# One-hot tiles with the columns of nodes innermost, and a table of places expanded once

## The diff under test

The one-hot tile was laid out with the 8 columns of nodes outside and the 128 places innermost; now the places are outside and the 8 columns innermost, so that a column's 128 elements lie 16 bytes apart. The comparison on VectorE read the place of a node with step 0 along its innermost 128 elements; it now reads 8 places of nodes with step 1, repeated over the outer dimension, and a table `iotas` in which each of the 128 places stands eight times. GpSimd makes this table once, and the first `flag_group` waits for it too. The tables move within `g_bc` so that `iotas` (512 words) fits; it lies over the fp32 tables of `tri` and `iota`, which have been copied by then. ScalarE writes, and TensorE loads, the columns with the step of 16 bytes; their instructions are the same in number and size.

```diff
-        tri_f, iota_f = tables_s[:, 0:P], tables_s[:, P:2 * P]
-        base_f = tables_s[:, 2 * P:2 * P + KB * KB]
-        node_f, unit_f = tables_s[:, NT - 2 * KB:NT - KB], tables_s[:, NT - KB:NT]
+        base_f = tables_s[:, 0:KB * KB]
+        node_f, unit_f = tables_s[:, KB * KB:KB * KB + KB], tables_s[:, KB * KB + KB:KB * KB + 2 * KB]
+        tri_f, iota_f = tables_s[:, NT - 2 * P:NT - P], tables_s[:, NT - P:NT]
+        iotas = g_bc[:, NT - 2 * P:NT + 2 * P].bitcast(F16).rearrange("p (c k) -> p c k", k=HALF)
...
-        lower = onehot_mem[:, 0:lower_w].bitcast(F16).rearrange("p (h k c) -> p h k c", h=3, c=P)
+        lower = onehot_mem[:, 0:lower_w].bitcast(F16).rearrange("p (h c k) -> p h c k", h=3, c=P)
...
-        at_tab = [NT]
+        at_tab = [NT + 2 * P]
...
+                    pool.wait_ge(tables_copied, 4)
+                    nc.gpsimd.tensor_copy(iotas, iota16.unsqueeze(2).to_broadcast([P, P, HALF])) \
+                        .then_inc(tables_copied, 1)
...
-                    nc.scalar.activation(lower[:, n % 3, k, :], iota16, ACT.Square,
+                    nc.scalar.activation(lower[:, n % 3, :, k], iota16, ACT.Square,
                                          bias=pos_f[:, n * HALF + k:n * HALF + k + 1]).then_inc(act_step, 1)
...
-                    dve.wait_ge(tables_copied, 4)
+                    dve.wait_ge(tables_copied, 5)
...
-                    nc.vector.tensor_tensor(lower[:, buf], iota16.unsqueeze(1).to_broadcast([P, HALF, P]),
-                                            lower16[:, cols].unsqueeze(2).to_broadcast([P, HALF, P]),
+                    nc.vector.tensor_tensor(lower[:, buf], iotas, lower16[:, cols].unsqueeze(1).to_broadcast([P, P, HALF]),
                                             ALU.is_equal).then_inc(onehot_dve, 1)
...
-                    ins = nc.tensor.matmul(LISTS[r // HALF][:, bass.ts(r % HALF, KB)], lower[:, buf, k, :],
+                    ins = nc.tensor.matmul(LISTS[r // HALF][:, bass.ts(r % HALF, KB)], lower[:, buf, :, k],
                                            upper[:, r % 2, h * HALF + k, :],
```

More of the change, by code:

```diff
@@ L1357 @@
     tables = np.concatenate([
-        lane[:, None] < lane[None, :],
-        np.broadcast_to(turn, (P, P)),
         np.broadcast_to(np.repeat(block * (n + 1), kb), (P, kb * kb)),
@@ L1362 @@
         np.broadcast_to(block, (P, kb)),
+        lane[:, None] < lane[None, :],
+        np.broadcast_to(turn, (P, P)),
     ], axis=1).astype(np.float32)
```

## The computation

```python
def _laplacian(A):
    d = jnp.sum(A, axis=-1)
    dinv = 1.0 / jnp.sqrt(d)
    return A * dinv[:, None] * dinv[None, :]
def _poly(A, theta):
    t = jax.nn.sigmoid(theta)
    P = jnp.eye(A.shape[-1], dtype=A.dtype)
    seg = P
    for i in range(theta.shape[0]):
        seg = seg @ A
        P = P + seg * t[i]
    return P
S = _laplacian(_poly(_laplacian(A), theta))
rank = jnp.argsort(jnp.argsort(-S, axis=-1), axis=-1)
S = S * jnp.where(rank < k, 1.0, 0.0)     # k = 4
x = (S @ x) @ W.T + b
...
# three more layers: A @ x with residuals and layernorms
```

## The kernel as it stood

| | |
|---|---|
| time, median of 3 runs | 538.63 us (537.38 to 539.73) |
| the profiled execution | 534.63 us, span 532.9 us |
| busy in the span | PE 413.2, VectorE 365.2, GpSimd 275.2, ScalarE 156.9 us |
| mean granted TensorE clock | 0.829 |
| L802, one-hot on VectorE | 24 comparisons, first and last start 59.6 and 165.4 us |
| L573, L577, one-hot on ScalarE | 64 and 8 activations |

### One profiled run, no edit

How to read it: one execution, slowest core, us unless ns; L and a number is a source line. 1 busy time by engine, 2 the same in 40 slices (tenths; PEclk the granted TensorE clock), 3 DMA queues, 4 the chain that set the end, 5 groups by cost and what they waited for, 6 DMA issues and landing times.

```text
span 532.9 us, 14129 instructions
## 1 busy us (share of the span) xinstructions
PE 413.2 (78%) x5494; PEld 285.1 (53%) x5494; DVE 365.2 (69%) x849; ACT 156.9 (29%) x288; POOL 275.2 (52%) x336
## 2 busy tenths in 40 slices
PE   0892676668675699899989999999899924994991
PEld 0882665657675444445444444444454423894991
DVE  1664998989866236777766876776776876558746
ACT  4585878788135111101111110011111000111113
POOL 0554665757460066767777776777777350000000
PEclk9996655655555799999999999999899975797896
DMA  7979898894561099888988987899888300000001
GB/s 273 274 263 309 282 294 268 274 322 180 177 218 69 16 354 356 328 280 292 341 332 309 349 318 290 302 342 347 305 327 310 118 17 5 7 4 1 4 4 39
DMA packets 34486, 118.60 MB, mean 223 GB/s; under 512 B 13008, under 2 KB 19280, under 8 KB 21456
## 3 DMA queue, kind: packets, MB, share of 16 engines
q1 hardware_dynamic: 21120, 56.04, 31.8%
q0 software_dynamic: 13312, 61.75, 31.0%
HBM read 110.56 MB, written 18.87 MB: 243 GB/s over the span
## 4 chain that ended last, share of the span: by engine, by line
PE 24%; DVE 22%; DMA 18%; issue 15%; ACT 8%; POOL 8%; SPq 2%; DVEq 1%; POOLq 0%; ACTq 0%
DMA listed_f<-adjT,picks 7%; PE bank L1125 6%; PE bank L1126 6%; PE bank L1127 6%; DVE slots L726 4%; DMA gathered<-xw,gather_idx 4%; POOL slots L486 3%; POOL gathered L500 3%; DMA slots<-adj 3%; DMA row<-adj 3%; ACT slots L557 2%; DVE x_mem L802 2%; DMA r_pairs<-slots 2%; DVE row L923 2%; PE bank L1320 1%
## 5 line engine op out<-in xcount | busy, mean ns | idle before, releaser
L1182 PE MATMUL bank<-ident,slots 128*128 128x128 f16 x512 | 59.3, 309 | 49.2 <-ACT slots L557 42.7
L1125 PE MATMUL bank<-slots,listed 128*128 128x512 f16 x256 | 97.0, 379 | 0.0
L1126 PE MATMUL bank<-slots,listed 128*128 128x512 f16 x256 | 97.0, 379 | 0.0
L1127 PE MATMUL bank<-slots,listed 128*128 128x512 f16 x256 | 97.0, 379 | 0.0
L486 POOL DMA_INDIRECT slots<-r_pairs,picks x64 | 65.0, 1016 | 38.9 <-PE bank L1127 21.5
L1182 PEld LDWEIGHTS bank<-ident,slots 128*128 128x128 f16 x512 | 51.2, 144 | 53.7 <-ACT slots L557 32.4
L477 POOL DMA_INDIRECT listed_f<-adjT,picks x64 | 62.4, 974 | 21.3 <-issue 16.5
L500 POOL DMA_INDIRECT gathered<-xw,gather_idx x60 | 57.3, 955 | 23.6 <-issue 13.2
L620 ACT ACTIVATE listed<-listed_f,t_scaled 128x128 f16<-128x128 f32 x64 | 25.1, 400 | 107.3 <-DMA listed_f<-adjT,picks 100.0
L878 DVE SCALAR_TENSOR_TENSOR listed<-listed_f,t_scaled,listed 128x128 f16<-128x128 f32 x64 | 21.5, 351 | 51.3 <-ACT listed L620 48.5
L1125 PE MATMUL bank<-slots,at 128*128 128x64 f16 x512 | 50.8, 199 | 2.6 <-DVE slots L1041 2.6
(11 more groups left out here) (197 smaller groups left out, 993.0 us busy)
## 6 DMA issues: line engine op xcount, KB each, us to landing
r_pairs<-slots SPq DMA_DIRECT2D x16, 1024.0 KB, 9.9
slots<-r_pairs SPq DMA_DIRECT2D x16, 1024.0 KB
slots<-adj SPq DMA_DIRECT2D x10, 1024.0 KB, 8.2
row<-adj SPq DMA_DIRECT2D x6, 1024.0 KB, 6.8
listed_f<-adjT SPq DMA_DIRECT2D x16, 64.0 KB, 9.4
own_pairs<-listed SPq DMA_DIRECT2D x16, 64.0 KB, 9.5
own_l<-own_pairs SPq DMA_DIRECT2D x16, 64.0 KB
listed_f<-adjT,picks POOLq DMA_INDIRECT x64
```

What stands on the lines that cost most here:

```text
L1125: nc.tensor.matmul(acc, lhs_hi, rhs_hi, start=start, stop=False, skip_group_check=skip)
L1126: nc.tensor.matmul(acc, lhs_hi, rhs_lo, start=False, stop=False, skip_group_check=skip)
L1127: return nc.tensor.matmul(acc, lhs_lo, rhs_hi, start=False, stop=stop, skip_group_check=skip)
L1182: ins = nc.tensor.transpose(banks[t][:, :].bitcast(F16)[:, bass.ts(k, P)], nat[u][:, part, bass.ts(h * KB // 2 + k, P)], ident16[:, :])
```

## Timing with the edit

The edit cost 3.0% of the run time.

The changed kernel takes 554.26 us (median; 550.42 to 558.10) where the kernel before takes 538.51 us beside it: a ratio of 1.030, 95% interval 1.025 to 1.035. It became slower by about 16 us. The profiled execution has a span of 548.7 us, against 532.9 us before.

What follows compares the result with a forecast made beforehand. VectorE was taken to bound the kernel between 59 and 142 us. Faster comparisons save 5.9 us to 131 us, 1.8 us behind and about 1 us in the tail: 8.7 us, less 2 us, giving 532.0 us, range 528.5 to 538.0.

Steps and rivals of the forecast that it cites:

- The sum: Chain of waits: 5.9 us to 131 us, 1.8 us behind, about 1 us in the tail; 8.7 us, 2 us given back.
- the rival: One-hot steps: comparison keeps 1.27 us, each ScalarE L573 needs 0.1 us more, 0.8 us per step, about 545 us; slower 0.10.
- The rule named beside the rival: SBUF accesses: each access crossing to a new 16-byte line pays a penalty; no row of before shows one.
- gave back 2 us of the gain: ScalarE: 2 us off the 8.7 us, as VectorE's savings beyond ScalarE's waits for loads are not had.
- nearly as full: ScalarE beside VectorE, 59 to 142 us: claimed nearly as full, waiting only 1.24 us for the load at 104.33.
- The faster comparison: VectorE's L802: 0.68 us instead of 1269 ns, 0.59 us less for each, with innermost step one in all three operands.
- 8.7 us less 2 us: Chain of waits: the faster comparison saves 8.7 us, of which 2 us is given back for ScalarE.
- one double comparison on the path in each of five turns to 131 us: Row blocks: each turn of two blocks has one double comparison on the path; 5 x 1.18 = 5.9 us saved.
- three comparisons behind it: Path behind 131 us: three faster comparisons save 1.8 us.
- 1 us in the tail: Tail of one-hot steps, still ended by ScalarE's own one-hot: about 1 us saved.
- GpSimd's copy: GpSimd from about 46 us: the new copy takes 1 to 2.4 us before VectorE's 4.10 us idle time; costs nothing.

## Review

### Why the prediction was wrong

The prediction was faster by 6.6 us, at 532.0 us; the kernel became slower by about 16 us and lies outside the range.

**The main cause.** ScalarE writes its one-hot columns one element every 16 bytes, and eight such activations take 4.88 us where they took 2.46 us. There are eight such steps, 8 x 2.42 = 19.4 us. Three of the eight lay on the chain of waits before (78.64, 110.89 and 165.70 us), seven lie on it after the change. With only ScalarE's tiles in the new layout and all else as before, the kernel took 550.98 us (ratio 1.025); with only ScalarE's tiles in the old layout and all else as changed, 535.55 us (ratio 0.996), against 536.84 us for the kernel before beside them. Both runs also moved TensorE's loads of these eight tiles, but eight matmuls with them cost only 0.28 us more (0.24 to 0.52 us), 2.2 us in all.

**The step that failed: ScalarE's instructions taken at the price of before.** The sum had no term for them, and named their price only in the rival, with 0.1 us for each activation and a total of 545 us. They cost 4.88 / 8 - 2.46 / 8 = 0.30 us more each, three times that. The rival had two parts. That ScalarE's strided writes lengthen its one-hots was right and too small in size; that the comparison keeps its 1.27 us was wrong. Its chance (0.10 for slower) was too low: no row of before showed an activation that writes with a step, so the old duration was no evidence for the new form. The change kept their number and their size, and I read that as keeping their time. The rule named beside the rival, from the Trainium skill (SBUF — State Buffer, Door 1: The DMA port swizzle), is that each access that crosses to a new 16-byte line pays a penalty and that two hits on a line absorb it. The trace agrees nearly, in a run that gave ScalarE's tiles steps of 2 to 16 bytes: with eight elements to 16 bytes (a step of 2) eight activations took 2.45 us, with two (a step of 8) 2.63 us, with one 4.87 us.

**ScalarE's waits: counted for the gain alone.** The prediction gave back 2 us of the gain because ScalarE was "nearly as full" and waited only 1.24 us for one load. Busy it was 61.5 of the 83 us between 59 and 142 us, and VectorE 77.5. So it was not nearly full. What it waited for was mostly TensorE, and TensorE waits for ScalarE in turn: after the change its transposes waited 32.6 us for ScalarE's split between 59 and 152 us. ScalarE's waits in that stretch before and after (waited us in total, times, longest; L573 and L577 are its one-hot, L563 and L567 copies of transposes, L548 the row sums, L1153 and L1156 the matmuls with the one-hot tiles, L1182 and L1185 the transposes):

```profile
ACT x_mem L573 <- PE bank L1153: 8.1, 5, 1.7
ACT at L563 <- PE bank L1182: 4.7, 1, 4.7
ACT at L548 <- DMA row<-adj: 3.5, 2, 2.2
ACT at L548 <- DMA slots<-adj: 2.3, 2, 1.2
...
ACT x_mem L577 <- PE bank L1156: 12.0, 5, 2.5
ACT at L567 <- PE bank L1185: 2.3, 3, 1.2
```

The 5.8 us of waits for loads are gone. The waits before the one-hots stayed and grew, so the longer one-hots found little to hide behind: four turns of two row blocks, from the first one-hot to the fifth, took 75.2 us (61.75 to 136.90) instead of 65.7 us (61.49 to 127.20), 2.4 us more for each, about the 2.42 us that one step's activations cost more.

**TensorE's strided loads: a term that was missing.** The prediction priced no change of TensorE's loads, neither in the sum nor in the rival. A load went from 104 to 171 ns, eight matmuls from 0.24 to 0.52 us. With 24 of 32 steps so, and ScalarE's one-hots and VectorE's comparisons at the old speed, the kernel took 540.40 us, ratio 1.008: 3.6 us by the medians. Set against the faster comparison, this accounts for the run with ScalarE's tiles in the old layout coming out only 0.4% ahead of the kernel before. Where the 3.6 us lie isn't shown: in the one trace of that kernel the lists are finished 0.07 us later than before (171.13 and 171.06 us).

**The faster comparison: right in rate, the count on the path too high.** 0.68 us was forecast, from the VectorE copy of as many fp16 elements, and 0.685 us measured. The rule of the Trainium skill (VectorE: DVE Perf Modes, What auto-detection actually checks) is that the rate doubles when every tensor is 16-bit with a step of one. The part on the step holds here: 685 ns where all three have a step of one, 1218 ns where one of three has step 0, a factor of 1.78. All tensors were fp16 in every run, so the part on 16 bits isn't tested. The worth was put at 8.7 us less 2 us, with one double comparison on the path in each of five turns to 131 us, three comparisons behind it, and 1 us in the tail. The chain of before has only three double comparisons to 131 us, one of them at 92.01 us, then three comparisons behind it, and none in the tail. The other pieces of it (start us, us, what):

```profile
59.67 2.60 DVE x_mem L802 x2
...
124.30 2.53 DVE x_mem L802 x2
...
132.00 1.31 DVE x_mem L802
...
139.29 2.27 DVE x_mem L802 x2
```

At 0.59 us for each these nine comparisons make 5.3 us, where the prediction had 8.7. With and without the expanded table, and ScalarE's tiles in the old layout in both, the kernel took 535.55 and 540.40 us, so the faster comparison is worth 4.9 us there by the medians, and 2.8 us in the traces up to the finished lists. In the changed kernel its worth wasn't measured by itself. The chain of its row blocks has no comparison, so a still faster one couldn't shorten that chain; and the kernel with only ScalarE's part of the change, with old comparisons but also without the strided loads of VectorE's tiles, was not slower than the whole.

**GpSimd's copy: right.** The prediction put the copy that makes the expanded table at 1 to 2.4 us and its cost at nothing, as VectorE waits behind it. It took 1.04 us, delayed VectorE's first flags by 1.1 us (47.45 and 46.35 us), and VectorE then still waited 2.56 us for ScalarE's row sum, which waited for a load.

```profile
46.38 1.04 POOL L457 COPY g_bc<-listed 128x1024 f16<-128x1024 f16 x1
...
51.20 0.16 DVE L722 RECIPROCAL c_row<-deg 128x1 f32<-128x1 f32 x1 [2.56 <-ACT at L552]
```

What stays open: how the 16 us split to the microsecond. 19.4 us of longer activations, some 4 us of loads and the lost waits don't add up as separate terms. ScalarE and TensorE wait for each other, which may be why, but no run shows it.

### What to carry to other kernels

A change of a tile's layout changes the price of every instruction that touches the tile, not only of the one it is made for: list the writers and readers, and for each ask what its step becomes, even where its count and size stay the same. If no row shows an instruction in its new form, its old duration is not its price, and when its engine is the next to bind, its risk belongs in the likeliest case and not in a tail. Here each producer could keep its own layout in the same buffer, as the consumer took one column at a time anyway: that kernel took 535.55 us against 536.84 us before, which is only 0.4% for the whole work.

### What the runs showed of the hardware that I had not expected

- ScalarE, 128 fp16 elements written by one activation: 0.31 us each in a row at steps of 2 and 4 bytes, 0.33 us at 8, and 0.61 us at 16 bytes (eight took 2.45, 2.48, 2.63 and 4.87 us). I had thought of 0.1 us more at the most.
- TensorE, a weight load of 128 fp16 columns: 104, 105, 115 and 170 ns at steps of 2, 4, 8 and 16 bytes, all at a granted clock of about half speed (0.50 to 0.58 in these stages, mostly the 1.2 GHz level).
- VectorE, a comparison of 1024 fp16 elements: 685 ns with steps of one in all operands and 1218 ns with step 0 in one of the two inputs, whichever it was.
